# Width-64 causal attention: the mask moved from TensorE matmuls into VectorE's pass for the maximum

### What does this kernel compute?

```python
qkv = normed @ W_qkv.T + b_qkv
q, k, v = (qkv[..., 0], qkv[..., 1], qkv[..., 2])      # 16 heads x 64
scores = jnp.einsum('bqhd,bkhd->bhqk', q, k)
causal_mask = jnp.triu(jnp.ones((seq, seq), dtype=bool), k=1)
scores = jnp.where(causal_mask, -jnp.inf, scores)
attn = jax.nn.softmax(scores, axis=-2)                 # over the queries
z = jnp.einsum('bhqk,bkhd->bqhd', attn, v)
return z @ W_o.T + b_o
```

### What was edited?

The mask matmuls are dropped, and each score matmul starts its own part of the bank. VectorE's two maxima per head become two operations that add the mask (now 256 columns of float32 in SBUF), multiply by -1, write the result back to the bank and take the minimum along the columns, which is the negated maximum. ScalarE's exponential then reads the negated scores with a scale of -1. VectorE's two waits ahead of each head become separate instructions, each with a semaphore increment behind it (`wait_alone`). The counts of the other instructions stay.

```diff
@@ -777,7 +777,7 @@
         v_projected, v_ready, scores_ready, negmax_ready = sem("v_projected"), sem("v_ready"), sem("scores_ready"), sem("negmax_ready")
         exp_done, rsum_ready, vr_ready = sem("exp_done"), sem("rsum_ready"), sem("vr_ready")
         pv_ready, zT_ready, out_done, x_updated = sem("pv_ready"), sem("zT_ready"), sem("out_done"), sem("x_updated")
-        out_step, pool_passed, stats_done = sem("out_step"), sem("pool_passed"), sem("stats_done")
+        out_step, pool_passed, dve_passed, stats_done = sem("out_step"), sem("pool_passed"), sem("dve_passed"), sem("stats_done")
         block = begin()
 
         @block.sync
@@ -814,16 +814,12 @@
                 if s.known(0, 2):
                     pe.wait_ge(exp_done, s.n(0, 2, -2))
                 for h in range(2):
-                    diagonal = psS[a][h][:, :].rearrange("p (t c) -> p t c", t=2)[:, :, 0:P]
-                    pe.matmul(diagonal, m.identity_bf[:, :], m.causal[:, :].unsqueeze(1).to_broadcast([P, 2, P]),
-                              start=True, stop=False, skip_group_check=True)
-                for h in range(2):
                     r = slice(64 * h, 64 * h + 64)
-                    pe.matmul(psS[a][h][:, 0:SEQ], kT[r, a, 0:P], qT[r, a, :], start=False, stop=False,
+                    pe.matmul(psS[a][h][:, 0:SEQ], kT[r, a, 0:P], qT[r, a, :], start=True, stop=True,
                               tile_position=(64 * h, 0), skip_group_check=True)
                 for h in range(2):
                     r = slice(64 * h, 64 * h + 64)
-                    pe.matmul(psS[a][h][:, SEQ:384], kT[r, a, P:SEQ], qT[r, a, P:SEQ], start=False, stop=True,
+                    pe.matmul(psS[a][h][:, SEQ:384], kT[r, a, P:SEQ], qT[r, a, P:SEQ], start=True, stop=True,
                               tile_position=(64 * h, 0), skip_group_check=True).then_inc(scores_ready, 1)
 
             def project(s):
@@ -890,9 +886,9 @@
                         act.wait_ge(negmax_ready, s.n(0, 2, h + 1))
                         if h == 0 and s.known(0, 2):
                             act.wait_ge(pv_ready, s.n(0, 1, -1))
-                        act.activation(probs[:, a, h, 0:SEQ], psS[a][h][:, 0:SEQ], ACT.Exp, bias=negmax[:, a, 2 * h:2 * h + 1],
+                        act.activation(probs[:, a, h, 0:SEQ], psS[a][h][:, 0:SEQ], ACT.Exp, scale=-1.0, bias=negmax[:, a, 2 * h:2 * h + 1],
                                        accum_out=sums[:, a, 2 * h:2 * h + 1])
-                        act.activation(probs[:, a, h, SEQ:384], psS[a][h][:, SEQ:384], ACT.Exp, bias=negmax[:, a, 2 * h + 1:2 * h + 2],
+                        act.activation(probs[:, a, h, SEQ:384], psS[a][h][:, SEQ:384], ACT.Exp, scale=-1.0, bias=negmax[:, a, 2 * h + 1:2 * h + 2],
                                        accum_out=sums[:, a, 2 * h + 1:2 * h + 2]).then_inc(exp_done, 1)
                 if s.has(-1):
                     act.wait_ge(pv_ready, s.n(-1, 1, 1))
@@ -910,12 +906,14 @@
                 if s.has(0):
                     a = s.parity(0)
                     for h in range(2):
-                        dve.wait_ge(scores_ready, s.n(0, 2, h + 1))
                         if s.known(0, 2):
-                            dve.wait_ge(exp_done, s.n(0, 2, h - 3))
-                        dve.tensor_reduce(negmax[:, a, 2 * h:2 * h + 1], psS[a][h][:, 0:SEQ], AX_X, ALU.max, negate=True)
-                        dve.tensor_reduce(negmax[:, a, 2 * h + 1:2 * h + 2], psS[a][h][:, SEQ:384], AX_X, ALU.max,
-                                          negate=True).then_inc(negmax_ready, 1)
+                            wait_alone(dve, exp_done, s.n(0, 2, h - 3), dve_passed)
+                        wait_alone(dve, scores_ready, s.n(0, 2, h + 1), dve_passed)
+                        for t, of in enumerate((slice(0, SEQ), slice(SEQ, 384))):
+                            last = dve.tensor_tensor_reduce(out=psS[a][h][:, of], in0=psS[a][h][:, of], in1=m.causal[:, 0:of.stop - of.start],
+                                                            scale=-1.0, scalar=-NEG, op0=ALU.add, op1=ALU.min,
+                                                            accum_out=negmax[:, a, 2 * h + t:2 * h + t + 1])
+                        last.then_inc(negmax_ready, 1)
                         if h == 0 and s.has(1):
                             take_kv(s)
                 if s.has(1) and not s.has(0):
@@ -1416,7 +1414,7 @@
     m.xT8 = xT[:, :].rearrange("p (g n) -> p g n", n=512)
     m.xT16 = xT[:, :].rearrange("p (b n) -> p b n", n=SEQ)
     m.identity, m.identity_bf, m.ones = sb("identity", [P, P]), sb("identity_bf", [P, P], BF16), sb("ones", [P, P])
-    m.causal, m.upto = sb("causal", [P, P], BF16), sb("upto", [P, SEQ])
+    m.causal, m.upto = sb("causal", [P, SEQ]), sb("upto", [P, SEQ])
     m.stats = sb("stats", [P, TILES, 6])
     m.stats4 = m.stats[:, :, :].rearrange("p (g k) c -> p g k c", k=4)
     m.stats2 = m.stats[:, :, :].rearrange("p (b t) c -> p b t c", t=2)
@@ -1516,7 +1514,7 @@
             pool.affine_select(out=m.identity[:, :], in_=m.identity[:, :], compare_op=ALU.not_equal, fill=1.0, base=0,
                                pattern=[[-1, P]], channel_multiplier=1).then_inc(pool_step, 1)
 
-            pool.affine_select(out=m.causal[:, :], in_=m.causal[:, :], compare_op=ALU.is_ge, fill=NEG, base=0,
+            pool.affine_select(out=m.causal[:, 0:P], in_=m.causal[:, 0:P], compare_op=ALU.is_ge, fill=NEG, base=0,
                                pattern=[[1, P]], channel_multiplier=-1)
             pool.affine_select(out=m.upto[:, 0:P], in_=m.upto[:, 0:P], compare_op=ALU.is_ge, fill=0.0, base=0,
                                pattern=[[1, P]], channel_multiplier=-1).then_inc(pool_step, 1)
```

### What does the profiler show before the change?

The page is one execution under the profiler, slowest core; times in us unless marked ns, Lnnn a source line. Parts: engine busy times, 40 slices in busy tenths (PEclk is TensorE's granted clock), DMA queues, the critical chain, the costliest instruction groups (busy, mean ns, idle before and its releaser), DMA issues. The chain is left out here.

```text
span 2942.6 us, 71873 instructions
## 1 busy us (share of the span) xinstructions
PE 2582.3 (88%) x21177; PEld 1696.7 (58%) x21177; DVE 1958.5 (67%) x4869; ACT 1577.3 (54%) x3823; POOL 490.1 (17%) x1071
## 2 busy tenths in 40 slices
PE   5999999796999776649999999999999977999798
PEld 3777777553666444426666666666666644666454
DVE  6666666645878457737787777877778755888211
ACT  2555555423777422226777776777777753666310
POOL 2111111101221000002221222222222203332000
PEclk9999999996999887758999999999999987999899
DMA  4000000001322000002222222222222202222001
GB/s 128 1 0 0 0 0 0 1 1 44 77 70 72 1 1 0 0 17 76 73 72 71 71 75 69 71 73 71 72 71 71 75 25 62 70 66 66 1 0 29
DMA packets 123330, 128.37 MB, mean 44 GB/s; under 512 B 17402, under 2 KB 102222, under 8 KB 123215
## 3 DMA queue, kind: packets, MB, share of 16 engines
q1 hardware_dynamic: 123214, 126.94, 16.0%
HBM read 85.36 MB, written 39.88 MB: 43 GB/s over the span
## 5 line engine op out<-in xcount | busy, mean ns | idle before, releaser
L631 DVE TENSOR_REDUCE a_rowmax<-a_psS 128x2 f32<-128x512 f32 x1536 | 996.0, 685 | 303.9 <-PE a_psS L443 284.1
L561 ACT ACTIVATE a_probs<-a_psT 128x512 f32<-128x512 f32 x1536 | 882.4, 595 | 332.5 <-PE a_psT L455 305.2
L443 PE MATMUL a_psS<-stackk,stackq 65*128 65x256 bf16 x3072 | 607.8, 280 | 103.8 <-DMA stackk<-mask_dram 54.9
L455 PE MATMUL a_psT<-stackq,stackk 98*128 98x256 bf16 x3072 | 593.6, 275 | 14.3 <-ACT a_probs L561 4.7
L443 PEld LDWEIGHTS a_psS<-stackk,stackq 65*128 65x128 bf16 x3072 | 237.2, 98 | 335.0 <-DVE a_rowmax L631 180.2
L469 PE MATMUL a_psO<-a_probs,values 128*32 128x256 f32 x6144 | 414.5, 388 | 0.0
L455 PEld LDWEIGHTS a_psT<-stackq,stackk 98*128 98x128 bf16 x3072 | 275.9, 98 | 115.1 <-ACT a_probs L561 54.0
L893 ACT ACTIVATE a_probs<-a_psS,a_negmax 128x256 f32<-128x256 f32 x256 | 121.2, 473 | 257.0 <-DVE a_negmax L917 257.0
L469 PEld LDWEIGHTS a_psO<-a_probs,values 128*32 128x32 f32 x6144 | 161.0, 109 | 148.3 <-issue 72.1
L730 POOL TENSOR_SCALAR a_negmax<-a_rowmax 128x16 bf16<-128x16 f32 x192 | 48.5, 252 | 984.5 <-DVE a_rowmax L631 982.7
L569 ACT ACTIVATE a_oT<-a_psO 128x256 f32<-128x256 f32 x384 | 145.6, 379 | 46.2 <-PE a_psO L469 46.2
(11 more groups left out here) (192 smaller groups left out, 4140.4 us busy)
## 6 DMA issues: line engine op xcount, KB each, us to landing
a_scratch<-a_parts SPq DMA_DIRECT2D x96, 384.0 KB, 2.8
stackq<-a_scratch SPq DMA_DIRECT2D x192, 96.0 KB
stackk<-a_scratch SPq DMA_DIRECT2D x192, 96.0 KB
stackq<-a_scratch SPq DMA_DIRECT2D x192, 64.0 KB
stackk<-a_scratch SPq DMA_DIRECT2D x192, 64.0 KB
stackq<-a_scratch SPq DMA_DIRECT2D x192, 32.0 KB
stackk<-a_scratch SPq DMA_DIRECT2D x192, 32.0 KB
stackq<-a_negmaxT SPq DMA_DIRECT2D x384, 4.0 KB
```

The source lines that it names most:

```text
L443: mm = pe.matmul(psS[h % 2][:, t * SEQ:(t + 1) * SEQ], stackq[0:MASK_ROW + 1, b, h, t * P:(t + 1) * P], stackk[0:MASK_ROW + 1, b, h, :], s ...
L455: mm = pe.matmul(psT[h % 2][:, t * SEQ:(t + 1) * SEQ], stackk[0:MAX_ROW + 2, b, h, t * P:(t + 1) * P], stackq[0:MAX_ROW + 2, b, h, :], sta ...
L561: act.activation(probs[:, h // 4 % 2, h % 4, :], psT[h % 2][:, :], ACT.Exp, scale=w.exp_scale).then_inc(exp_done, 1)
L631: dve.tensor_reduce(rowmax[:, s.parity(1), h, :], psS[h % 2][:, :].rearrange("p (t k) -> p t k", t=2), AX_X, ALU.max).then_inc(max_done, 1)
```

### How long did it take before?

| | |
|---|---|
| median of 3 runs | 2939.5 us (2938.18 to 2943.69) |
| the profiled execution's own time | 2944.34 us |
| its span | 2942.6 us |
| busy over the span | PE 88%, PEld 58%, DVE 67%, ACT 54%, POOL 17% |
| 300 to 500 us, in the first attention (200 us) | PE busy 194.15, DVE 128.03, ACT 101.83, POOL 32.49; PEclk 1.00 |
| score matmuls 128x256 / 128x128 in 150 to 650 us | 428 ns / 270 ns of one |
| VectorE, mean of one, in 150 to 510 us | maximum over 256 columns 420 ns, over 128 columns 281 ns; adding the bias to v (from a bank and SBUF, 128x256) 416 ns |

### Faster or slower?

The kernel needs nearly the same time, 0.38% less.

The kernel after the change takes 2926.98 us (median of 20 runs, 2920.74 to 2937.65) against 2938.51 us before (median of 20). The ratio is 0.9962, with a 95% interval of 0.9952 to 0.9972, so 11 us faster, with an interval of 8 to 14 us. The profiled execution has a span of 2933.9 us against 2942.6 us.

The account below looks back on a forecast made before the run. TensorE bounds the 3.93 us step, then VectorE's loop: 3.55 + 0.4 (reads) + 0.2 (waits) = 4.15 us, 0.22 us more, 28 us over 128 steps; part may hide, so 2962 us, range 2922 to 3005 us.

Parts of the forecast that it names:

- What bounds the kernel before: First attention: TensorE sets the 3.93 us step, 3.60 us without the 0.33 us mask; VectorE's loop is the next limit.
- VectorE's slack: First attention, each step: VectorE waits 0.38 us for the projected q; without that wait its loop takes 3.55 us.
- The cost of the accumulator reads: VectorE, each step: four separate reads at 0.07 to 0.1 us each, with added latency about 0.4 us.
- 0.1 us of latency: Ahead of head 1's exponentials: the accumulator read delays them by 0.1 us, counted within the about 0.4 us.
- a masked pass over 256 columns: VectorE's new pass with the mask: should itself cost what the maximum did, 420 ns.
- The separate waits: VectorE, ahead of each head: four separate waits a step, estimated at 0.1 us for each head, 0.2 us in all.
- The sum: VectorE's step in the first attention: 3.55 + 0.4 + 0.2 = 4.15 us, 0.22 us above the kernel before.
- The case named for the other side: VectorE folds the accumulator's write into the pass, waits cost 0.05 us each: step 3.75 us, time 2916 us.

### Why was the prediction wrong?

The forecast was 2962 us, slower by 22 us, and the kernel became 11 us faster, 2926.98 us. The main cause of the measured outcome: in a step, which takes one pair of heads through the pipeline, the mask matmuls held TensorE, which set the step of 3.93 us, for 0.33 us of it. Without them the limit passes to VectorE's loop, which has grown by the change to 3.78 us and stays under 3.93. With the mask left out altogether the kernel took 2906.96 us against 2946.88 us; with the mask matmuls put back into the changed kernel, so that the mask is added twice, its ratio to the kernel before was 1.0009 (0.9989 to 1.0030), and the gain was gone.

- **What bounds the kernel before: right.** The forecast took TensorE's work as the limit, its step at 3.60 us without the mask, and VectorE's loop as next. With no mask at all the steps bound by TensorE are 3.60 us.
- **VectorE's slack: too small, 0.38 us where 0.52 us was there.** The forecast took the idle time that the trace prints before the copy of q for the whole slack. Idle time is counted from the end of the instruction before, but two VectorE instructions in a row overlap: the one over 128 columns lasts 0.28 us and the next can start 0.20 us after its start. The step that has the 0.38 us wait also lasts only 3.88 us on VectorE (402.39 to 406.27); those of 3.93 us have 0.42 to 0.43. With no mask and no wait for TensorE the loop took 3.41 us, not 3.55. The trace of the kernel before already showed this loop, in a step behind a batch's end where q does not wait: 3.44 us from reciprocal to reciprocal.

```profile
156.72 0.18 DVE L927 RECIPROCAL a_rsum<-a_sums 128x4 f32<-128x4 f32 x1 [1.07 <-ACT a_probs L895]
...
157.25 0.28 DVE L917 TENSOR_REDUCE a_negmax<-a_psS 128x1 f32<-128x128 f32 x1
157.45 0.47 DVE L941 TENSOR_SCALAR a_qT<-a_psQ,l_bqk 128x256 f32<-128x256 f32 x1
...
160.16 0.18 DVE L927 RECIPROCAL a_rsum<-a_sums 128x4 f32<-128x4 f32 x1 [0.98 <-ACT a_probs L895]
```

- **The cost of the accumulator reads: the step that failed most.** The forecast said four reads of 0.07 to 0.1 us each plus 0.1 us of latency, about 0.4 us. The reads exist (142 ns each), but each that has an instruction behind it starts at the same moment as that instruction, so they fill no turn of their own. The whole masked pass with its reads added 0.20 us a step, from 3.58 us with plain maxima and the same waits to 3.78 us. Of this, 0.12 us is the way from head 1's first pass to its exponential, 0.77 us where it was 0.65, so the forecast's 0.1 us of latency was about right; for the four reads' own time, forecast at 0.3 to 0.4 us, about 0.08 us is left, and the passes share it. That a masked pass over 256 columns costs what the maximum did was right: 428 against 420 ns.
- **The separate waits: close.** 0.2 us was forecast; plain maxima with separate waits had 0.16 us more between the reciprocal and the first pass. All of it lies ahead of head 0, where VectorE has just waited for ScalarE. Ahead of head 1 VectorE is busy and the waits cost nothing. With one of the two waits taken out of each pair the step was 3.69 us and the ratio 0.9921 (0.9899 to 0.9943).
- **The sum.** 3.41 + 0.16 + 0.20 = 3.77 us, against 3.78 measured and 4.15 forecast. Of the miss, 0.14 us lie in the slack, 0.20 in the masked pass and its reads, and 0.04 in the waits. So the sign turned: 0.15 us a step gained in place of 0.22 lost.
- **The case named for the other side was nearer, but for another reason.** It had the accumulator folded into the pass, a step of 3.75 us and 2916 us. The step came out at 3.78 us with the accumulator read separately. That the two are near is luck: the case took the loop 0.14 us too long and left out the 0.20 us of the masked pass. Another 11 us of time were lost to what the forecast had not looked at, the steps that are not regular.
- **The irregular steps: missing.** A batch was 8 x 3.93 + 0.90 us (GpSimd copies the next tokens ahead of scaling the values, and TensorE waits) + 0.45 us (the output bias on TensorE) = 32.79 us. It is now 8 x 3.78 + 0.37 (the token copy) + 1.59 (adding to x and the statistics, on VectorE) + 0.08 (the step behind the long one, 3.86 us; no run shows why, and with one separate wait fewer it is 3.69 us like the rest) = 32.28 us, 32.30 measured. Of the 1.20 us that the eight steps gain, 0.71 us is given back, since what comes on top of them grew from 1.35 to 2.04 us. Without the statistics the changed kernel's ratio to the kernel before was 0.9928, and the kernel before without them 0.9995 (0.9981 to 1.0009): hidden before, paid after.

What stays open: 16 batches at 0.49 us are 7.8 us, and the medians differ by 11.5 us, with an interval that begins at 8 us. In the two traces 6.8 us lie ahead of the first feed-forward stage and about 2 us behind its start, where the code is the same: from the first to the last gate matmul of the first two feed-forward stages, with the second attention between them, it is 465.6 us before and 463.6 us after. In the traces of the six other kernels the same stretch lasts 462.7 to 468.0 us, so 2 us there are within the spread of single executions. What the medians gain beyond 7.8 us is not explained.

### What carries over to other kernels?

When work leaves the engine that sets the step, price the new limit by the next engine's loop, and take its slack from starts to starts, not from the idle time that the profile prints, since successive instructions overlap. In this kernel an extra accumulator read cost its latency where another engine waited for it, and a separate wait cost time only where the engine had nothing in hand. Count the irregular steps as well: work that hid behind the old limit once a batch is paid when its own engine becomes the limit, here 0.76 us for two statistics of 0.49 us.

### What did the runs show of the hardware?

- VectorE's accumulator read (142 ns) has the same start as the instruction behind it, at 400.71 and again at 400.96 us in the kernel after; a loop with four of them a step grew by 0.20 us in all, for passes and reads together.
- The masked pass reads a bank and SBUF and writes the same bank at about the pace of a plain maximum: 428 against 420 ns for 256 columns; the next instruction starts 0.34 us after its start in both. Over 128 columns q starts 0.25 us after it, against 0.20 us after the plain maximum.
- A separate wait with its increment costs 0.08 to 0.10 us where the engine has just waited: from the reciprocal to the first operation it is 0.16 and 0.32 us for plain maxima with none and with two, 0.26 and 0.36 us for masked passes with one and with two. Where the engine has work in hand, ahead of head 1, it costs nothing. The Trainium skill's page "VectorE: DVE Perf Modes", section "Two Vector instructions with no wait between them", has waits and semaphore operations handled by the sequencer alone; that head 1's pass follows v in 0.33 us, with plain waits and with separate ones, agrees.
